# GpSimd's loads ahead of clearing, table pairs ahead of weight scaling, and a new order of the last node tiles in a two-layer graph network kernel

**Profiler page.** The page is one execution under the profiler, slowest core; times in us unless marked ns, Lnnn a source line. Parts: engine busy times, 40 slices in busy tenths (PEclk is TensorE's granted clock), DMA queues, the critical chain, the costliest instruction groups (busy, mean ns, idle before and its releaser), DMA issues.

```text
span 4004.2 us, 116734 instructions
## 1 busy us (share of the span) xinstructions
PE 3628.9 (91%) x24044; PEld 2998.4 (75%) x24044; DVE 3234.6 (81%) x10935; ACT 687.8 (17%) x1422; POOL 2989.1 (75%) x3152
## 2 busy tenths in 40 slices
PE   7999999998999999899879999999899989989998
PEld 6777777777777777777657777777787778777776
DVE  5888888888888888888867788787788788778887
ACT  1021212212121221212211111111111111111111
POOL 7777777777777777777757777777777777777776
PEclk8999999999999999999989999899899999999999
DMA  4333333333333333333323333333333333333332
GB/s 135 81 86 87 86 87 86 88 87 86 86 86 89 84 88 87 86 86 87 88 59 79 80 79 80 80 80 80 79 80 80 80 79 80 80 79 81 80 80 67
DMA packets 474938, 334.48 MB, mean 84 GB/s; under 512 B 294887, under 2 KB 418150, under 8 KB 474258
## 3 DMA queue, kind: packets, MB, share of 16 engines
q0 software_dynamic: 150608, 256.47, 24.3%
q1 hardware_dynamic: 308690, 66.47, 8.4%
q10 hardware_dynamic: 14960, 5.62, 0.6%
HBM read 312.18 MB, written 16.06 MB: 82 GB/s over the span
## 4 chain that ended last, share of the span: by engine, by line
PE 27%; issue 22%; POOL 20%; DVE 12%; DMA 7%; SPq 7%; DVEq 4%; ACTq 2%; ACT 0%; POOLq 0%
POOL rows L642 19%; PE bank L1369 7%; PE bank L1334 5%; DMA rows<-table,src 5%; PE bank L1371 5%; SPq L511 4%; PE w_pair L1352 4%; PE w_pair L1348 3%; DVE sh_vec L980 2%; DVEq L1060 2%; DVE sh_dot L985 2%; DVE hot L974 2%; DMA src<-in_src 2%; SPq L391 1%; ACTq L818 1%
## 5 line engine op out<-in xcount | busy, mean ns | idle before, releaser
L642 POOL DMA_INDIRECT rows<-table,src x3124 | 2954.8, 946 | 995.9 <-issue 895.4
L1369 PE MATMUL bank<-hot,prod 128*128 128x96 f32 x6448 | 1397.4, 299 | 280.8 <-DVE acc L1054 267.7
L1369 PEld LDWEIGHTS bank<-hot,prod 128*128 128x128 f32 x6448 | 1040.1, 199 | 435.0 <-DVE acc L1054 321.4
L1371 PE MATMUL bank<-hot,prod 128*128 128x48 f32 x6448 | 1154.0, 262 | 0.0
L1371 PEld LDWEIGHTS bank<-hot,prod 128*128 128x128 f32 x6448 | 1021.3, 200 | 0.0
L716 ACT ACTIVATE hidden<-bank 128x256 f32<-128x256 f32 (+1 forms) x806 | 395.6, 491 | 2954.3 <-PE bank L1334 1174.2
L1334 PE MATMUL bank<-attr,fc1w 128*128 128x256 f32 (+1 forms) x1612 | 765.8, 559 | 21.0 <-ACT hidden L716 15.7
L1348 PEld LDWEIGHTS w_pair<-fc2w,hidden 100*128 100x128 f32 x3224 | 583.7, 201 | 225.3 <-issue 225.3
L980 DVE TENSOR_TENSOR sh_vec<-rows,bank 128x384 f32<-128x384 f32 x806 | 445.3, 552 | 349.9 <-DMA rows<-table,src 318.7
L1348 PE MATMUL w_pair<-fc2w,hidden 100*128 100x192 f32 x3224 | 623.2, 338 | 0.0
L1352 PE MATMUL w_pair<-fc2w,hidden 128*128 128x384 f32 x1612 | 620.0, 509 | 0.0
(11 more groups left out here) (126 smaller groups left out, 1730.2 us busy)
## 6 DMA issues: line engine op xcount, KB each, us to landing
rows<-table ACTq DMA_DIRECT2D x6800, 0.6 KB
rows<-table SPq DMA_DIRECT2D x6000, 0.6 KB
rows<-table,src POOLq DMA_INDIRECT x3124
attr<-in_attr SPq DMA_DIRECT2D x201, 64.0 KB
attr<-in_attr SPq DMA_DIRECT2D x201, 40.0 KB
sph<-in_sph SPq DMA_DIRECT2D x98, 64.0 KB
x_in_t<-in_xt SPq DMA_DIRECT2D x49, 96.0 KB, 2.5
x_in<-in_x SPq DMA_DIRECT2D x49, 80.0 KB, 3.8
```

Of the source, the lines that this page charges most:

```text
L642: return nc.gpsimd.indirect_dma_start(out=rows[:, slot, t, :], out_offset=None, in_=d[f"table{l}"][0:NT * P, :], in_offset=bass.IndirectOf ...
L1369: mm(ps[:, 0:AB_COLS], p[:, 0:C_AT], o[:, 0:SPH, :].rearrange("p b w -> p (b w)"), start=(t == 0), stop=last, skip_group_check=True)
L1371: done = mm(ps[:, AB_COLS:COUNT_COLS], p[:, C_AT:PROD], o[:, 0:SPH + 1:SPH, :], start=False, stop=last, skip_group_check=True)
```

**Starting point.**

- median of three executions: 4005.48 us
- profiled execution: its time / its span: 4006.03 us / 4004.2 us
- PE (matmul) busy: 3628.9 us, 91%
- DVE busy: 3234.6 us, 81%
- POOL (GpSimd) busy: 2989.1 us, 75%
- ACT busy: 687.8 us, 17%
- POOL gathers (L642), 3124 of them: 2954.8 us busy, 946 ns each

**Computes.**

```python
f0 = x0 @ Wl1_0 * a * inv8                       # per node: the table that edges gather from
f1 = jnp.einsum('num,uv->nvm', x1, Wl1_1) * a[..., None] * inv32
h = jax.nn.silu(edge_scalars @ (Wfc1 / jnp.sqrt(jnp.float32(FC_IN))))
w = h @ (Wfc2 / jnp.sqrt(jnp.float32(FC_H)))     # per edge: 192 weights, w0..w3
e0 = f0[edge_src]; e1 = f1[edge_src]
mid0 = w0 * e0 * sh0
mid1 = w3 * jnp.einsum('eum,em->eu', e1, sh1) / jnp.sqrt(3.0)
mid2 = w1[:, :, None] * e0[:, :, None] * sh1[:, None, :]
mid3 = w2[:, :, None] * e1 * sh0[:, :, None]
# smean: segment sum over edge_dst / count; then mixed by weights, gated by alpha
x = _layernorm(x + (sc + alpha * conv))          # layer 1 starts from this x
```

**Patch.** On GpSimd the clearing of `acc` moves behind a third index list and behind its loads of weights and of the first edges. On VectorE all pairs of table tiles, and the copies of the iota into PSUM, move ahead of the scaling of the weights; TensorE waits for the loaded weights, and for the scaled ones only ahead of the first node tile. The pieces of the last two node tiles get step numbers of their own (C is 403, `end` is 403 too). The product of a node tile with its self weights becomes a piece of its own. For the last chunk the one-hot matrix is spread ahead of the wait for its rows, and the sums of the chunks C-3 and C-2 are added ahead of that chunk's products and one step earlier.

```diff
+    end = max(C, base[-1] + 11)
+    LAST = ({"load": end - 4, "stage": end - 1, "self": end, "conv": end, "base": end, "gate": end + 1, "mix": end + 2,
+             "stats": end + 3, "root": end + 3, "norm": end + 4, "trans": end + 3, "copy": end + 4, "maps": end + 4, "out": end + 5,
+             "resid": end + 10, "clear": end + 5, "store0": end + 9, "store1": end + 9},
+            {"load": end - 1, "stage": end + 2, "self": end + 1, "conv": end + 2, "base": end + 5, "gate": end + 6, "mix": end + 7,
+             "stats": end + 8, "root": end + 6, "norm": end + 9, "trans": end + 5, "copy": end + 7, "maps": end + 6, "out": end + 8,
+             "resid": end + 11, "clear": end + 8, "store0": end + 10, "store1": end + 10})
...
-            nc.gpsimd.memset(acc[:, :, :], 0.0).then_inc(acc_zeroed, 1)
             nc.gpsimd.iota(bound_i[:, :, :], pattern=[[P, -(-n_bounds // BODY)], [0, BODY]], base=0,
                            channel_multiplier=0).then_inc(iota_made, 1)
             pool.wait_ge(weights_zeroed, 7)
...
             for b in range(2):
                 pool.dma_start(*src_load(b * BODY, BODY, b)).then_inc(early_src_in[b], 16)
                 pool.dma_start(*sph_load(b * BODY, BODY, b)).then_inc(early_sph_in[b], 16)
+            nc.gpsimd.memset(acc[:, :, :], 0.0).then_inc(acc_zeroed, 1)
...
-            table_pairs(1)
+            table_pairs(len(mine))
+            dve.wait_ge(pair_act, pairs_by(1, n_quads))
+            for h in range(2):
+                own(nc.vector.tensor_copy(iota_ps[h], iota[:, :]))
             dve.wait_ge(weights_in, 16 * len(act_loads))
             dve.wait_ge(more_weights_in, 16 * len(pool_loads))
...
+                last = isinstance(c, int) and c == C - 1
+                if last:
+                    spread(g, h)
                 dve.wait_ge(rows_in[slot], rows_landed(l, c, k))
...
-                    if in_range(c - 3, C):
+                    if in_range(c - 3, C) and not (isinstance(c, int) and C <= c < C + 2):
                         add_sums(l, c - 3, k - 3)
+                    if isinstance(c, int) and c == C:
+                        add_sums(l, C - 2, (C - 2) % ROUND)
...
+                    if isinstance(c, int) and c == C - 1:
+                        add_sums(l, C - 3, (C - 3) % ROUND)
                     if in_range(c, C):
                         spreads(l, c, k)
                         products(l, c, k)
...
-            pe.wait_ge(weights_ready, 1)
+            pe.wait_ge(weights_in, 16 * len(act_loads))
+            pe.wait_ge(more_weights_in, 16 * len(pool_loads))
...
+            def self_part(n):
+                b = buf(n)
+                if isinstance(n, int) and n == 0:
+                    pe.wait_ge(weights_ready, 1)
+                node_bank(0, n)
+                pe.wait_ge(node_in[b], node_loads(0, n))
+                self_mm(b)
```

More of the change, by code:

```diff
@@ L87, in build @@
     base = [BODY * (n + BEHIND) for n in range(NT - 2)]
[L88 to L92, removed]
+    AFTER = {"load": 4, "stage": 4, "self": 5, "conv": 5, "base": 5, "gate": 6, "mix": 7, "stats": 8, "root": 9, "norm": 9, "trans": 10,
+             "copy": 11, "maps": 11, "out": 12, "resid": 12, "clear": 13, "store0": 18, "store1": 15}
+    end = max(C, base[-1] + 11)
[5 more added lines that the diff above has]
+             "resid": end + 11, "clear": end + 8, "store0": end + 10, "store1": end + 10})
+    last_step = end + 11
+    assert head + ROUND * n_rounds <= min(end - 4, C)
     n_far = C // ROUND * 2
@@ L326, in held, with over_steps, tile @@
             return value if isinstance(value, int) else eng.snap(value)
-        def over_steps(eng, step, last):
+        def over_steps(eng, step):
             def at_step(s):
-                def tile(off):
+                def tile(piece):
                     for n in range(NT):
-                        if base[n] + off == s:
+                        if (base[n] + AFTER[piece] if n < NT - 2 else LAST[n - (NT - 2)][piece]) == s:
                             return n
@@ L343, in over_steps, with tile @@
                     for k in range(ROUND):
-                        def tile(off, k=k):
-                            if (k - off) % BODY:
+                        def tile(piece, k=k):
+                            if (k - AFTER[piece]) % BODY:
                                 return None
-                            return i * (ROUND // BODY) + ((head + k - off) // BODY - BEHIND)
+                            return i * (ROUND // BODY) + ((head + k - AFTER[piece]) // BODY - BEHIND)
                         step(i * ROUND + (head + k), k, tile)
-            for s in range(head + ROUND * n_rounds, last + 1):
+            for s in range(head + ROUND * n_rounds, last_step + 1):
                 step(s, s % ROUND, at_step(s))
@@ L564, in step @@
                         load_group(l, c, k)
-                    if tile(LOAD) is not None:
-                        if l == 1 and isinstance(c, int) and tile(LOAD) == 0:
+                    if tile("load") is not None:
+                        if l == 1 and isinstance(c, int) and tile("load") == 0:
                             sp.wait_ge(res_stored[0], 16 * (NT - 1))
                             sp.wait_ge(res_stored[1], 16)
-                        load_node(l, tile(LOAD))
-                    if l == 0 and isinstance(c, int) and tile(STORE[0] - 1) == NT - 1:
+                        load_node(l, tile("load"))
+                    if l == 0 and isinstance(c, int) and c == end + 8:
                         for e in range(0, 2 * PAIR, PAIR):
@@ L575, in step @@
                             load_far_src(1, e, e // BODY)
-                    if tile(STORE[l]) is not None:
-                        store_node(l, tile(STORE[l]))
+                    if tile(f"store{l}") is not None:
+                        store_node(l, tile(f"store{l}"))
                     tile_after = far_tiles(c, k, FAR_LOAD)
@@ L584, in step @@
                     fetch_far(l, c, k)
-                over_steps(sp, step, base[NT - 1] + STORE[l])
+                over_steps(sp, step)
             sp.wait_ge(outside_ready, 1)
@@ L656, in _ @@
                 pool.wait_ge(table0_stored[k], 16 * len(range(k, n_quads, RING)))
-            over_steps(pool, lambda c, k, tile: gather(0, c, k), C - 1)
+            over_steps(pool, lambda c, k, tile: gather(0, c, k) if in_range(c, C) else None)
             pool.wait_ge(tab_stored[0], 16 * (NT - 1))
             pool.wait_ge(tab_stored[1], 16)
-            over_steps(pool, lambda c, k, tile: gather(1, c, k), C - 1)
+            over_steps(pool, lambda c, k, tile: gather(1, c, k) if in_range(c, C) else None)
             pool.wait_ge(outside_ready, 1)
@@ L825, in step @@
                         hidden_act(l, c, k)
[L826 to L835, removed]
+                    if l == 0 and tile("copy") is not None:
+                        copy_xt(tile("copy"))
+                    if l == 0 and tile("out") is not None:
+                        maps_out(tile("out"))
+                    if tile("stage") is not None:
+                        stage(l, tile("stage"))
+                    if tile("root") is not None:
+                        deviation(l, tile("root"))
+                    if l == 0 and tile("clear") is not None:
+                        clear(tile("clear"))
                     scale_far(l, c, k)
                     fetch_far(l, c, k)
-                over_steps(act, step, base[NT - 1] + (CLEAR if l == 0 else ROOT))
+                over_steps(act, step)
             act.wait_ge(outside_ready, 1)
@@ L946, in _ @@
                                     third, None, ALU.mult).then_inc(weights_ready, 1)
[L947 to L950, removed]
             def count_outside():
@@ L1001, in windows, with spread @@
                 take_harmonics(h, b, k % BODY).then_inc(sph_copied, 1)
+            def spread(g, h):
+                dve.wait_ge(sph_copied, g + 1)
+                dve.wait_ge(hot_made, g + 1)
+                spread_hot(h, sph_ps[h]).then_inc(hot_ready, 1)
             def spreads(l, c, k):
                 g, h, slot = chunk_no(l, c), half(l, k), slot_of(l, c, k)
+                last = isinstance(c, int) and c == C - 1
+                if last:
+                    spread(g, h)
                 dve.wait_ge(rows_in[slot], rows_landed(l, c, k))
@@ L1014, in spreads @@
                 sh_times(h, slot, sph_ps[h]).then_inc(vec_made, 1)
-                dve.wait_ge(hot_made, g + 1)
-                spread_hot(h, sph_ps[h]).then_inc(hot_ready, 1)
+                if not last:
+                    spread(g, h)
                 dve.wait_ge(vec_made, g + 1)
@@ L1181, in step @@
                 def step(c, k, tile):
-                    if in_range(c - 3, C):
+                    if in_range(c - 3, C) and not (isinstance(c, int) and C <= c < C + 2):
                         add_sums(l, c - 3, k - 3)
+                    if isinstance(c, int) and c == C:
```

(46 more changed lines are left out.)

**Forecast.** Both layers were taken to run at GpSimd's gather pace, so only start, gap and tail would change: 9.5 + 3 + 1.2 = 13.7 us gained, about 3991.8 us, in a range of 3986 to 3997.5 us.

**Outcome.** Run time stayed within half a per cent, up by 0.17%.

The changed kernel took 4012.72 us in the median of 14 executions, the kernel before 4007.06 us in 14: a ratio of 1.0017 with a 95% interval of 1.001 to 1.0023. It is 5.7 us slower, where 13.7 us faster had been forecast.

What follows compares the result with a forecast made beforehand.

Steps and rivals of the forecast that it cites:

- start: Up to layer 0's first gather: loads issued before the clearing bring it from 49.99 us to near 40.5 us, 9.5 us gained.
- gap between the layers: Last rows of layer 0 to layer 1's first gather, 24.1 us: shorter chain gains 3.5 less 0.6, about 3 us net.
- tail: End of the kernel: spreading (0.46 us) and one addition (0.7 us) come ahead of the last sum, 1.2 us gained.
- from about 5 us to 18 us: GpSimd's start: its loads go out in this stretch (12.8 us), and the clearing's 21.0 us then end near 39 us.
- The table then runs on at its unhindered pace: Table stage: four quads in 9.7 us, thirteenth near 36.6 us, scaling and storing about 4 us, first gather near 40.5 us.
- Inside the layers the change moves nothing: Both layers run at GpSimd's pace, 1562 gathers of about 1.25 us with issue, some 1953 us; no change there.
- The other side: Rival: slow early GpSimd issues, clearing ending near 50 us, no gain between layers; time near 4004 us; chance of same 0.06.

**Why the prediction was wrong.**

**The main cause.** The forecast was a sum of three gains: start 9.5 us, gap between the layers 3 us, tail 1.2 us. By the traces the start lost 8.3 us, and the other two gained 2.6 and 0.9 us. The change loses because VectorE's casts now run into GpSimd's clearing. A cast of 24 elements that took 0.18 us before took 15.07 us, from 23.30 to 38.37 us, while the clearing ran from 17.27 to 38.33 us. All but the first five of VectorE's pairs of table tiles stand behind the casts in its order, TensorE's banks stayed full, and TensorE stood still for 11.84 us. The first gather came at 58.31 us instead of 49.99 us, and the layers behind it made nothing of that up. With only the three casts, and the subtraction that uses them, put behind the table pairs, the kernel took 4003.11 us where before took 4006.82 us; with the casts left in place but written as sums with a column of zeros, they took 0.17, 0.57 and 1.84 us in the midst of the clearing, and the kernel 4007.41 us where before took 4012.41 us. So without the collision the change gains 3.7 to 5.0 us; with it, it loses 5.7 us. With the clearing cut into 16 pieces the cast was held again, and the kernel took 4014.35 us against 4006.82 us for the kernel before.

The Trainium skill, "SBUF — State Buffer", section "Who interferes with whom", says that copy, cast and tensor_scalar on VectorE can take a form that needs the pair of SBUF ports shared with GpSimd, that one then blocks the other fully, and that a tensor_tensor with both inputs in SBUF meets only GpSimd instructions that read SBUF. By that rule the casts wait for the clearing and the sums don't; the traces agree, with 15.07 and 0.17 us. That the casts run in a faster form fits this case's rows: 1612 elements take 1.00 us as a cast and 1.83 us as a subtraction.

**The loads go out "from about 5 us to 18 us", and the clearing's 21.0 us "end near 39 us".** Right: 5.41 to 17.31 us, and 38.33 us.

**"The table then runs on at its unhindered pace", with the first gather at 40.5 us.** This is the step that failed, for two reasons. The larger is the one above: the prediction moved the clearing and didn't ask which instructions of VectorE would now run beside it. In the kernel before the casts waited for an index list that GpSimd made behind its clearing (VectorE idled 3.75 us for it), so that wait had kept the two apart; the change took it away. The smaller is the pace: four quads in 9.7 us, read from one good stretch of the trace, were taken for all thirteen. Three kernels were free of the collision: with the casts written as sums, with the casts behind the pairs, and with the first edges' loads behind the clearing besides. Their last table pair ended at 40.6, 42.8 and 44.5 us instead of near 37 us, and their first gather came at 44.20, 46.40 and 47.32 us. In these single traces the start so gains 2.7 to 5.8 us, not 9.5. What holds the pace back is open in part. With the four loads of the first edges put behind the clearing the first gather was not earlier (47.32 us), so it isn't these loads. TensorE's lower clock (a granted share of 0.51 from 12 to 18 us in that run) is one candidate, and it doesn't need GpSimd's early loads: with the start of before, in which they go out only from 22.67 us, the clock in the same stretch was 0.50. Late loads of node features are the other: with the casts behind the pairs TensorE waited 2.73 us for one, at a full clock from 12 to 24 us. What each costs was not measured.

**Gap: "about 3 us net".** Right in its mechanism, somewhat large. From the staging of the last tile's sums on ScalarE to its last maps it was 13.45 us before (2013.22 to 2026.67) and 11.10 us after (2024.10 to 2035.20), and 11.09 to 11.11 us in all five further kernels with the new order: 2.35 us. From the last rows to layer 1's first gather, the stretch that the forecast was for, it was 24.14 us before, 21.47 us in the changed kernel and 21.5 to 21.8 us in the five: 2.3 to 2.7 us gained. From gather to gather the gain is less sure (27.35 us before, 24.72 us in the changed kernel, 24.9 to 26.8 us in the five), as VectorE took up the last rows 3.2 us after the last gather's start in the kernel before and up to 5.0 us after it in the others.

**Tail: "1.2 us".** About right: from the work on the last rows to the last norm it is 12.67 us, before 13.55 us, so 0.9 us. The five further kernels took 11.0 to 12.7 us for it, so the gain lies between 0.9 and 2.6 us.

**"Inside the layers the change moves nothing."** Neither shown nor refuted. The layers took 1952.2 to 1955.4 and 1954.9 to 1962.3 us in the seven traces. These fall into two groups: in three of them (the kernel before, the start of before with the new order, the casts as sums) a gather took 946 ns in the mean and layer 0 1952.2 to 1952.4 us, in the other four 948 ns and 1955.1 to 1955.4 us. GpSimd's program is the same in the changed kernel and in the one with sums, which are in different groups, so its instructions don't decide it; why the gathers differ is open, and a small loss in the layers isn't excluded. The new order at the ends alone, with the start of before, took 4004.93 us against 4006.82 us, a ratio of 0.9995 whose interval holds 1.

**The other side.** The prediction named slow issues on GpSimd, with the clearing ending near 50 us, as the way to no gain. The clearing ended on time; it was VectorE that it held.

**What to carry to other kernels.**

Before a long GpSimd instruction is moved, list the VectorE casts that will then run beside it, and find the wait that kept them apart before; here the move took away a wait of 3.75 us, and a cast of 0.18 us then took 15.07 us. By the Trainium skill, "SBUF — State Buffer", section "Who interferes with whom", copies and tensor_scalars belong on that list too; no run here shows it. Put such casts behind what the critical path needs, or write them as a tensor_tensor beside a clearing (for 1612 elements 1.84 us instead of the 1.00 us that the cast takes without a clearing; for 24 elements 0.17 us instead of 15.07 us beside it). And take the pace of a stage from the whole of it, not from its best stretch.

**What the runs showed that had not been expected.**

Cutting GpSimd's clearing into 16 pieces that start 1.35 us apart did not let VectorE in: a cast that began in the fourth piece ended at 38.96 us, behind the last piece (38.93 us), and took 17.28 us. The Trainium skill, "SBUF — State Buffer", section "Who interferes with whom", speaks of a block for the whole instruction; here it lasted for twelve further instructions that followed without a pause, and the measurement decides. Whether a pause between the pieces would let the cast in was not tried.

VectorE's table pairs, a tensor_tensor with one input in PSUM, took 0.55 to 0.56 us in the midst of the clearing (at 19.99 and 22.83 us), as they did without it.
